# Reordering the stages of a DLRM tower: Gram products, layers and gathered rows

**Profiler page.** How to read it: one execution, slowest core, us unless ns; L and a number is a source line. 1 busy time by engine, 2 the same in 40 slices (tenths; PEclk the granted TensorE clock), 3 DMA queues, 4 the chain that set the end, 5 groups by cost and what they waited for, 6 DMA issues and landing times.

```text
span 112.6 us, 3379 instructions
## 1 busy us (share of the span) xinstructions
PE 92.4 (82%) x1483; PEld 78.0 (69%) x1483; DVE 53.9 (48%) x145; ACT 44.6 (40%) x69; POOL 70.1 (62%) x70
## 2 busy tenths in 40 slices
PE   5918999995939999972966079999999998579992
PEld 2306888884818888851855069899889996579992
DVE  4067699999959389992007000064108303042020
ACT  5044596797474668892203030405021341002310
POOL 1778777777777777787777777777777760000000
PEclk9995899999999999999599755999999999985999
DMA  1999999999999995111269622221122120000000
GB/s 48 235 269 254 261 246 260 253 245 242 252 255 208 249 272 179 50 42 54 52 181 244 201 55 54 64 58 47 51 67 57 47 52 23 6 6 0 0 0 1
DMA packets 6110, 14.47 MB, mean 128 GB/s; under 512 B 1872, under 2 KB 2000, under 8 KB 6096
## 3 DMA queue, kind: packets, MB, share of 16 engines
q1 hardware_dynamic: 3984, 9.94, 35.6%
q0 software_dynamic: 2112, 4.33, 15.1%
HBM read 14.26 MB, written 0.00 MB: 127 GB/s over the span
## 4 chain that ended last, share of the span: by engine, by line
POOL 60%; issue 19%; PE 13%; DMA 4%; POOLq 1%; ACT 0%
POOL gathered L337 60%; DMA gathered<-tbl,gather_ids 3%; PE layer_bank L589 3%; PE gram_banks L540 2%; PE fill_bank L574 2%; PE gram_banks L589 2%; DMA gather_ids<-ids_gather 2%; PE layer_bank L574 1%; PE layer_bank L600 1%; POOLq L184 1%; PE fill_bank L565 1%; PE fill_bank L522 1%; PE pairs_bank L552 1%; PE layer_bank L565 0%; ACT y L420 0%
## 5 line engine op out<-in xcount | busy, mean ns | idle before, releaser
L337 POOL DMA_INDIRECT gathered<-tbl,gather_ids x66 | 69.9, 1060 | 22.1 <-issue 19.8
L396 ACT COPY columns<-fill_bank 128x512 f32<-128x512 f32 (+2 forms) x26 | 21.3, 830 | 37.6 <-PE fill_bank L522 25.6
L509 PE MATMUL fill_bank<-one_hot,table_hi 125*128 125x512 f32 (+1 forms) x80 | 31.1, 410 | 2.8 <-ACT table_hi L377 2.8
L435 DVE TENSOR_SCALAR one_hot<-shifted_ids 125x512 fp32r<-125x512 f32 (+1 forms) x80 | 27.7, 416 | 4.3 <-ACT shifted_ids L369 4.3
L509 PE MATMUL fill_bank<-one_hot,table_lo 125*128 125x512 f32 (+1 forms) x80 | 28.9, 379 | 0.0
L522 PE MATMUL fill_bank<-consts,gathered 128*128 128x128 f32 x66 | 11.7, 298 | 10.6 <-DMA gathered<-tbl,gather_ids 10.6
L509 PEld LDWEIGHTS fill_bank<-one_hot,table_hi 125*128 125x128 f32 x80 | 16.1, 202 | 6.2 <-ACT table_hi L377 3.2
L466 DVE STREAM_TRANSPOSE gram<-gram_banks 128x864 f32<-128x864 f32 x4 | 4.3, 1084 | 30.2 <-PE gram_banks L540 30.2
L522 PEld LDWEIGHTS fill_bank<-consts,gathered 128*128 128x128 f32 x66 | 8.4, 151 | 12.9 <-issue 9.9
L509 PEld LDWEIGHTS fill_bank<-one_hot,table_lo 125*128 125x128 f32 x80 | 15.1, 188 | 2.7
L540 PE MATMUL gram_banks<-columns 128*27 128x27 f32 x1024 | 13.9, 203 | 3.6 <-issue 3.2
(11 more groups left out here) (34 smaller groups left out, 44.6 us busy)
## 6 DMA issues: line engine op xcount, KB each, us to landing
table_raw<-tbl SPq DMA_DIRECT2D x10, 448.0 KB
spread_ids<-ids_one_hot SPq DMA_DIRECT2D x10, 256.0 KB, 8.6
gathered<-tbl,gather_ids POOLq DMA_INDIRECT x66, 6.0
w_pairs_sb<-w_pairs SPq DMA_DIRECT2D x1, 756.0 KB
table_raw<-tbl SPq DMA_DIRECT2D x10, 52.0 KB
w_dense_parts<-w_dense SPq DMA_DIRECT2D x1, 512.0 KB, 8.5
w_sb<-w SPq DMA_DIRECT2D x1, 512.0 KB, 7.5
dense<-dense_t SPq DMA_DIRECT2D x1, 256.0 KB, 7.0
```

The lines of the kernel that those rows point to most:

```text
L337: pool.indirect_dma_start(out=gathered[:, t, k, :], out_offset=None, in_=tables[GATHERED[k]], in_offset=bass.IndirectOffsetOnAxis(ap=gathe ...
L396: copy(*fill_copy(k)).then_inc(copied["act"], 1)
L435: nc.vector.tensor_scalar(one_hot[0:ROW_PARTS, q % ONE_HOT_RING, c, first:], shifted_ids[0:ROW_PARTS, q % SPLIT_RING, first:], float(c), N ...
L509: last = nc.tensor.matmul(fill_bank[k % FILL_BANKS][:, 0:BATCH - first], part[0:ROW_PARTS, q % SPLIT_RING, c, :], one_hot[0:ROW_PARTS, q % ...
```

**Old kernel.**

- time, median of 3: 112.67 us (112.16 to 117.29)
- profiled execution, span: 112.6 us
- TensorE busy (PE): 92.4 us, 82%
- GpSimd busy (POOL): 70.1 us, 62%
- VectorE, ScalarE busy: 53.9 and 44.6 us
- share of the chain that ended last: GpSimd's gathers 60%, issue 19%, PE 13%
- PE waiting for gathered rows after 60 us: 4.9 us in 2 waits, the longest 4.4 us

**Computes.**

```
e = stack([tbl_f[ids[:, f]] for f in range(26)], axis=1)   # (512, 26, 128) f32
combined = concatenate([dense[:, None, :], e], axis=1)     # (512, 27, 128)
gram = einsum('bnd,bmd->bnm', combined, combined)
z = concatenate([dense, gram[:, triu_i, triu_j]], axis=1)  # 128 + 351
h = concatenate([z, dense], axis=1)                        # (512, 607)
h = maximum(h @ W_top1 + b_top1, 0)                        # 607 -> 512
h = maximum(h @ W_top2 + b_top2, 0)                        # 512 -> 256
y = h @ W_top3                                             # (512, 1)
```

**Modification.** Only the order of the list changes. One lot of tile 1 no longer precedes tile 0's Gram product; the half table's one-hot product stands between the halves of that Gram. The first half of tile 1's Gram comes ahead of the first lot of tile 2 and of tile 0's turn. Tile 1's first and second layers come ahead of tile 2's Gram, tile 2's layers ahead of the last two lots of tile 3. Three dense products and a third layer stand between the halves of the last Gram, and tile 2's third layer ahead of the last turn.

```
-    order.append(early.pop(0))
-
-    order += [("gram", 0, 0), ("gram", 0, 1), *early, ("one_hot", WHOLE), *fills(2, lots[:1]), ("turn", 0)]
-
-    order += [("gram", 1, 0), *fills(2, lots[1:2]), *layer1(0, 0, 1),
-              ("gram", 1, 1), *layer1(0, 2, 3), *fills(2, lots[2:3]),
-              ("turn", 1), ("layer2", 0, 0), *fills(2, lots[3:]), ("layer2", 0, 1)]
-
-    order += [("gram", 2, 0), *layer1(1, 0, 1),
-              ("gram", 2, 1), *layer1(1, 2, 3), *fills(3, lots[:1]),
-              ("turn", 2), ("layer2", 1, 0), *fills(3, lots[1:2]), ("layer2", 1, 1), *fills(3, lots[2:3]),
-              *layer1(2, 0, 1), ("layer3", 0), *layer1(2, 2), *fills(3, lots[3:]), *layer1(2, 3)]
-
-    order += [("gram", 3, 0), ("gram", 3, 1), ("layer2", 2, 0), ("layer2", 2, 1), ("dense", 3, 0),
-              ("turn", 3), ("dense", 3, 1), ("dense", 3, 2), ("layer3", 1),
-              *layer1(3, 0, 1, 2, 3), ("layer2_both", 3), ("layer3", 2), ("layer3", 3)]
+
+    order += [("gram", 0, 0), ("one_hot", WHOLE), ("gram", 0, 1), *early]
+
+    order += [("gram", 1, 0), *fills(2, lots[:1]), ("turn", 0), ("gram", 1, 1),
+              *layer1(0, 0, 1, 2, 3), *fills(2, lots[1:2]), ("turn", 1),
+              ("layer2", 0, 0), *fills(2, lots[2:3]), ("layer2", 0, 1),
+              *layer1(1, 0, 1, 2, 3), *fills(2, lots[3:]), ("layer2", 1, 0), ("layer2", 1, 1)]
+
+    order += [("gram", 2, 0), *fills(3, lots[:1]), ("layer3", 0), ("gram", 2, 1), *fills(3, lots[1:2]),
+              ("turn", 2), *layer1(2, 0, 1, 2, 3), *fills(3, lots[2:3]),
+              ("layer2", 2, 0), ("layer2", 2, 1), *fills(3, lots[3:])]
+
+    order += [("gram", 3, 0), ("dense", 3, 0), ("dense", 3, 1), ("dense", 3, 2), ("layer3", 1),
+              ("gram", 3, 1), ("layer3", 2), ("turn", 3),
+              *layer1(3, 0, 1, 2, 3), ("layer2_both", 3), ("layer3", 3)]
```

**Estimate beforehand.** The prediction took the last tile's end, behind rows landing at 93.5 us, to set the time. Earlier transposes and four third-layer products leaving the path summed to 1.4 to 2.5 us less: 110.8 us, range 109.3 to 113.0.

**After the run.** New time over old: 1.056, so slower.

The changed kernel takes 119.19 us (median of 4, 117.79 to 122.72) against 112.41 us for the kernel before it: ratio 1.056, 95% interval 1.047 to 1.066. It is slower. The profiled execution is the one of 117.79 us.

The account below looks back on a forecast made before the run.

Parts of the forecast that it names:

- The last rows land at 93.5 us again: End of GpSimd's gathers for the last tile: unchanged by the new order, 90.30 + 3.18 = 93.5 us.
- The idle time of 4.4 us ahead of tile 2's first rows is given back: TensorE before the last rows: tile 1's Gram fills the 4.4 us, paying for tile 2's second layer, about 2 us.
- The last Gram starts at 95.0 us: Last tile, behind the last rows: its Gram can start at about 95.0 us, against 95.36 us before.
- The last packed pairs are then turned 0.9 to 2.0 us earlier: Transposes after the last packing: 0.9 us earlier with the Gram as slow as before, 2.0 us with halves at 1.75 us.
- The better end of the sum: Whole tail: 2.5 us less, of a sum of 1.4 to 2.5 us, with the last Gram's halves at 1.75 us.
- The strongest way to the other side: TensorE idles for last rows and packing, the clock halves, last layers partly take twice as long: 114.5 us.
- slower by over 2%: Outcome for the whole kernel's time, against the kernel before: chance 0.11.

**Why the prediction was wrong.**

The forecast was 110.8 us, 109.3 to 113.0; the changed kernel took 119.19 us against 112.41 us. The main cause of the loss is tile 2's second layer, moved from behind the last Gram to ahead of it. With it put back alone the changed kernel takes 114.82 us instead of 119.19 us; with the order before kept up to the last rows, and only this layer moved ahead of them and the new order of the last tile behind it, the kernel takes 117.29 us against 112.77 us for the kernel before. The layer's new place costs twice. TensorE reaches the last rows with no time to spare, so the layer's 1.9 us delay the last Gram (98.73 instead of 95.3 us, the stalls below included). And behind that Gram the layer had filled TensorE's wait for the packing; without it TensorE idles 1.3 us there and 0.6 us behind the turn (the transposes of the packed pairs), the granted clock falls to 0.5, its lower level of 1.2 GHz, and the last first layer takes 3.74 us instead of 2.25 us. With nine idle products in those two waits the clock stayed at 1.00, the layer took 2.28 us, and the time was 115.01 us, 3.2 us above the kernel before beside it. The second cause is nearly as large: 3.9 us by the medians come back when the weights are loaded early and the second layer is left ahead.

Step by step, what the prediction had and what came of it:

- The last rows land at 93.5 us again, as GpSimd isn't touched: right. The last gather is issued at 90.0 us after the change, and at 91.5 us before. It no longer matters: the last rows are transposed at 97.5 us, because TensorE comes to them late.
- The idle time of 4.4 us ahead of tile 2's first rows is given back and pays for the second layer ahead of the last rows: this is the step that failed. That idle time was the effect of 1.3 MB of weights in the DMA queues, which start when the first half Gram is done. The new order starts them at 53.1 us, 2.8 us earlier, and they now delay TensorE's own instructions: a stall of 3.89 us in tile 1's Gram. Three more stalls of 0.59, 1.79 and 1.70 us follow, where the Gram halves, 128 short products each, now stand with few long products between them; the four, 8.0 us together, take more than the 4.4 us given back. With the weights loaded early the long stall is gone and the changed kernel takes 115.30 us. In the old order the same edit removes the wait and brings nothing (113.51 us against 112.77 us); there TensorE waits 2.08 us for later rows instead.
- The last Gram starts at 95.0 us: it started at 98.73 us. This is the term that was off, by 3.7 us.
- The last packed pairs are then turned 0.9 to 2.0 us earlier: right in size, counted from the Gram's start, 6.8 us behind it instead of 8.0 us; but the later start and the clock outweigh it.
- The better end of the sum priced the two halves of the last Gram as products alone, 1.75 us each. The note beside the page before, that a gap within one group may be only missing records, allowed that; here it was wrong. In the trace after, the group of 128 products is complete on either side of each gap, and the gap of 2.1 us in the old last Gram ends 1.6 us after an instruction transfer, as those after the change do.
- The strongest way to the other side, TensorE idle behind the last rows and the clock at half in the last layers, 114.5 us: this mechanism came, at 1.5 us in the first layer. What it lacked is that TensorE could be late before the last rows at all, and so slower by over 2% was put at 0.11.

The Trainium skill, page "Runtime: NRT & Kernel Launch", section "Instruction fetch mechanics", says that a sequencer fetches its instructions in blocks of 16 KiB (256 instructions), the next one while it runs the present one, and that crossing into a block costs little and is mostly hidden. The trace agrees on the block: 11 transfers of 16,384 bytes, and the first three stalls 128 products apart, each product being a weight load and a matmul. It does not agree that the crossing is hidden: the 128 products between two of these stalls last 3.2 and 1.9 us, and the next block then comes 0.6 and 1.8 us too late, and under a transfer of weights 3.9 us. On the clock, the Trainium skill, page "TensorE: Matmul & The Clock Gate", section "Part 1: The HAM clock gate", says that activity releases a gate which otherwise halves the clock. The kernel with idle products in the waits agrees: 2.28 us instead of 3.74 us for the same 18 products.

Two things stay open. The shares of the loss are rough, as the intervals of the ratios are 1 to 3.5% wide on either side and the parts overlap: idle products alone, early weights alone and the second layer put back alone take away 3.9 to 4.4 us each by the medians, more in sum than the loss of 6.8 us. And with the second layer put back and the weights loaded early the ratio is 1.026 (interval 1.011 to 1.041), so something else in the change, in the order of the head or between the halves of the last Gram, costs a rest; which of them was not found.

**What to carry to other kernels.**

Before work is moved ahead of a late input, ask what the engine did where the work stood: a layer that fills a wait behind a Gram is free there, holds the clock up, and costs its full time ahead of it. Idle time ahead of one stage is slack only if its cause doesn't move with the order; follow the wait to the transfer that made it. A gap in the middle of a group, put down to "issue", is to be priced as time: look whether an instruction transfer ends just before it and how many products lie between two of them.

**What was not expected of the hardware.**

- TensorE's instructions come in transfers of 16,384 bytes, in the Gram products one for every 128 of them. From stall to stall in the changed kernel the transfers follow each other at 3.8 to 3.9 us (59.5, 63.3, 67.1, 71.0 us), and TensorE goes on 1.3 to 1.5 us after one ends. A Gram half of 128 products of 27 columns lasts 1.7 us, so two of them in a row outrun this supply.
- Data transfers hold these up: under 1.3 MB of weights two of them lay 7.2 us apart; with the weights loaded early, 3.7 us at the same place (53.1 and 56.8 us).
- Waits of 1.28 and 0.57 us, behind a Gram with a stall of 0.6 to 1.2 us within it, came with a halved clock in the products behind them in all three profiled executions that had them (3.74, 3.53 and 3.81 us for the layer); with nine products of 128x512 on zeros in the waits it stayed at 1.00. Such waits do not always halve it: ahead of tile 2's first layer 1.60, 0.32 and 0.34 us left it at 1.00 with the weights loaded early, and 1.29 and 0.49 us halved it where the second layer was put back as well.
